# Softmax of the head stages: exponentials per head from PSUM with shift and sum on ScalarE, and another order of the work

### Which function is being tuned?

```python
scores = jnp.einsum('bhqd,bhkd->bhqk', q, k) * scale      # 64 x 64 for each batch and head
scores = jnp.where(mask, scores, -jnp.inf)                # causal, or causal with every fourth key left out
attn = jax.nn.softmax(scores, axis=-1)
out = jnp.einsum('bhqk,bhkd->bhqd', attn, v)
out = out.transpose(0, 2, 1, 3).reshape(b, s, H * D) @ W_o (+ bias)
```

### Which lines change?

- The class of the softmax: VectorE takes the maxima and multiplies only these (128x8) by minus the scale. ScalarE makes the exponentials straight from PSUM with that as bias, one instruction for each head pair (128x64, eight for a bank), and each also gives the sum of its row through `accum_out`. The subtraction and the sum on VectorE are gone. The banks of scores are now held until the exponentials are made.
- Small heads: scores alternate between banks 0, 1 and 4, 5, and the exponentials between two buffers; TensorE makes the scores of two pairs ahead, after the turn of the exponentials.
- Wide heads: the order of the steps changes on TensorE, ScalarE and VectorE. Scores of both batches alternate and use four 64x64 tiles instead of two; in batch 1 of each pair the two heads lie in exchanged halves of the partitions. The staging copies of the input rows are gone.
- All hardware loops of the three stages are unrolled.

Below, the removed lines stand only for the class of the softmax; those of the two stages are in the kernel above.

```diff
-class Softmax:
-    def __init__(self, nc, m, name, sb, scale):
-        self.nc, self.m, self.scale = nc, m, scale
-        self.less = sb("less", [P, 2, BANK])
-        self.exps, self.probsT = sb("exps", [P, HP, 2, S]), sb("probsT", [P, HP, P])
-        self.mx, self.sums, self.recip = (sb(n, [P, 2, HP]) for n in ("mx", "sums", "recip"))
+class HeadSoftmax:
+    def __init__(self, nc, m, name, sb, scale, depth):
+        self.nc, self.m, self.scale, self.depth = nc, m, scale, depth
+        self.exps, self.probsT = sb("exps", [P, depth, HP, 2, S]), sb("probsT", [P, HP, P])
+        self.mx, self.shift, self.sums, self.recip = (sb(n, [P, 2, 2, HP]) for n in ("mx", "shift", "sums", "recip"))
...
-    def less_max(self, dve, b, j, bank):
-        nc = self.nc
-        scores = self.by_head(self.m.ps[:, bank, :])
+    def maxima(self, dve, t, b, bank):
+        V, j, par = self.nc.vector, 2 * t + b, t % 2
         self.scores_ready.wait(dve, j + 1)
-        nc.vector.tensor_reduce(self.mx[:, b, :], scores, axis=AX.X, op=ALU.max).then_inc(self.mx_ready.sem, 1)
+        V.tensor_reduce(self.mx[:, par, b, :], self.m.ps[:, bank, :].rearrange("p (h k) -> p h k", k=S), axis=AX.X,
+                        op=ALU.max).then_inc(self.mx_ready.sem, 1)
         self.mx_ready.wait(dve, j + 1)
-        nc.vector.tensor_tensor(self.by_head(self.less[:, b, :]), scores,
-                                self.mx[:, b, :].unsqueeze(2).broadcast_to([P, HP, S]), ALU.subtract
-                                ).then_inc(self.less_ready.sem, 1)
-    def exp(self, act, b, j):
-        self.less_ready.wait(act, j + 1)
-        self.nc.scalar.activation(self.exps[:, :, b, :], self.by_head(self.less[:, b, :]), ACT.Exp, scale=self.scale
-                                  ).then_inc(self.exps_ready.sem, 1)
-    def sum(self, dve, b, j):
-        nc = self.nc
-        self.exps_ready.wait(dve, j + 1)
-        nc.vector.tensor_reduce(self.sums[:, b, :], self.exps[:, :, b, :], axis=AX.X, op=ALU.add
-                                ).then_inc(self.sums_ready.sem, 1)
-        self.sums_ready.wait(dve, j + 1)
-        nc.vector.reciprocal(self.recip[:, b, :], self.sums[:, b, :]).then_inc(self.recip_ready.sem, 1)
+        if t >= 2:
+            self.exps_ready.wait(dve, j - 3)
+        V.tensor_scalar(self.shift[:, par, b, :], self.mx[:, par, b, :], -self.scale, None, ALU.mult
+                        ).then_inc(self.shift_ready.sem, 1)
+    def exp(self, act, t, b, bank):
+        j, par = 2 * t + b, t % 2
+        self.shift_ready.wait(act, j + 1)
+        if t >= 2:
+            self.recip_ready.wait(act, j - 3)
+        for h in range(HP):
+            ins = self.nc.scalar.activation(self.exps[:, t % self.depth, h, b, :],
+                                            self.m.ps[:, bank, h * S:(h + 1) * S], ACT.Exp, scale=self.scale,
+                                            bias=self.shift[:, par, b, h:h + 1],
+                                            accum_out=self.sums[:, par, b, h:h + 1])
+        ins.then_inc(self.exps_ready.sem, 1)
+    def reciprocals(self, dve, t, b):
+        self.exps_ready.wait(dve, 2 * t + b + 1)
+        self.nc.vector.reciprocal(self.recip[:, t % 2, b, :], self.sums[:, t % 2, b, :]
+                                  ).then_inc(self.recip_ready.sem, 1)
...
+        def bank(t, b):
+            return 4 * (t % 2) + b
...
+                def scores(t):
+                    for b in range(2):
+                        operands_ready.wait(pe, 4 * t + 2 * b + 2)
+                        if t >= 2:
+                            sm.exps_ready.wait(pe, 2 * t + b - 3)
+                        out = ps[:, bank(t, b), :]
+                        nc.tensor.matmul(out, m.ident_bf[:], mask_bf[:], start=True, stop=False)
+                        nc.tensor.matmul(out, q2[:, b].rearrange("p h i -> p (h i)"),
+                                         kb[:, b].rearrange("p h k -> p (h k)"), start=False, stop=True
+                                         ).then_inc(sm.scores_ready.sem, 1)
...
+                scores(0)
+                scores(1)
+                for t in range(PAIRS):
+                    turn_probs(t)
+                    if t + 2 < PAIRS:
+                        scores(t + 2)
+                    if t >= 1:
+                        turn_output(t - 1)
+                    values(t)
+                    if t >= 1:
+                        output(t - 1)
+                turn_output(PAIRS - 1)
+                output(PAIRS - 1)
...
+                def exp(t):
+                    if t >= 2:
+                        sm.turned.wait(act, 2 * (t - 1))
+                    for b in range(2):
+                        sm.exp(act, t, b, bank(t, b))
...
+                exp(0)
+                for t in range(PAIRS):
+                    copy_probs(t)
+                    if t >= 1:
+                        copy_output(t - 1)
+                    if t + 1 < PAIRS:
+                        exp(t + 1)
...
+                maxima(0)
+                maxima(1)
+                reciprocals(0)
+                for t in range(PAIRS):
+                    if t >= 1:
+                        divide(t - 1)
+                    if t >= 2:
+                        update(t - 2)
+                    if t + 2 < PAIRS:
+                        maxima(t + 2)
+                    if t + 1 < PAIRS:
+                        reciprocals(t + 1)
+                divide(PAIRS - 1)
+                update(PAIRS - 2)
+                update(PAIRS - 1)
...
+                def project(t, n):
+                    if t >= 1:
+                        pe.wait_ge(proj_used, 2 * (t - 1) + n + 1)
+                    if n == 0 and t >= 2:
+                        pe.wait_ge(v_copied, t - 1)
+                    for c in range(2):
+                        nc.tensor.matmul(ps[:, 2 * n + c, :], rows_of_pair(t), w[n][:, c * BANK:(c + 1) * BANK],
+                                         start=True, stop=False)
+                    for c in range(2):
+                        nc.tensor.matmul(ps[:, 2 * n + c, :], m.both[:], m.bqk_split[:, n, c * BANK:(c + 1) * BANK],
+                                         start=False, stop=True).then_inc(proj_ready, 1)
...
+                def turn(t, n):
+                    pe.wait_ge(rot_ready, 4 * t + 2 * n + 2)
+                    if n == 0 and t >= 1:
+                        sm.exps_ready.wait(pe, 2 * t)
...
+                def scores(t):
+                    pe.wait_ge(qkT_ready, 4 * t + 4)
+                    for b in range(2):
+                        nc.tensor.matmul(ps[:, 4 + b, :], m.ident_bf[:], m.causal_bf[:], start=True, stop=False)
+                    for hp in range(HP):
+                        for b in range(2):
+                            cols = slice(S * b, S * b + S)
+                            for h2 in range(2):
+                                rows, place = slice(S * h2, S * h2 + S), S * (h2 ^ b)
+                                ins = nc.tensor.matmul(ps[place:place + S, 4 + b, hp * S:(hp + 1) * S],
+                                                       qkT[rows, 0, hp, cols], qkT[rows, 1, hp, cols],
+                                                       start=False, stop=(hp == HP - 1))
+                            if hp == HP - 1:
+                                ins.then_inc(sm.scores_ready.sem, 1)
...
+                for t in range(PAIRS):
+                    if t + 1 < PAIRS:
+                        project(t + 1, 0)
+                    turn(t, 0)
+                    if t == 0:
+                        pe.wait_ge(bias_steps, 2)
+                    turn(t, 1)
+                    if t + 1 < PAIRS:
+                        project(t + 1, 1)
+                    if t >= 1:
+                        turn_probs(t - 1)
+                    scores(t)
+                    if t >= 1:
+                        values_product(t - 1)
+                    make_values(t)
+                    if t >= 1:
+                        output(t - 1)
...
+                def exp(t, b):
+                    if t >= 1:
+                        sm.probs_ready.wait(act, 2 * t + b - 1)
+                    sm.exp(act, t, b, 4 + b)
...
+                for t in range(PAIRS):
+                    copy_qk(t, 0)
+                    copy_qk(t, 1)
+                    if t >= 1:
+                        copy_turned(t - 1)
+                        copy_products(t - 1)
+                    exp(t, 0)
+                    copy_values(t)
+                    exp(t, 1)
...
+                for t in range(PAIRS):
+                    if t >= 2:
+                        attn_out(t - 2)
+                    sum_context(2 * t, 0, KT)
+                    if t + 1 < PAIRS:
+                        rope(t + 1, 0)
+                    measure_context(2 * t)
+                    sum_context(2 * t + 1, 0, KT // 2)
+                    if t + 1 < PAIRS:
+                        rope(t + 1, 1)
+                    for b in range(2):
```

(254 more changed lines are left out.)

323 lines of the change are left out of this document (63 added, 260 removed).

### Where does the old version spend its time?

One profiled execution on the slowest core, in us unless ns is written; L12 is line 12 of the kernel. 1 busy time (PEld: TensorE's weight loads), 2 busy tenths in 40 slices (PEclk: granted clock), 3 DMA queues, 4 the chain that ended last, 5 costly groups with the idle time before them and its releaser, 6 DMA issues. The chain is left out here.

```text
span 1243.2 us, 22158 instructions
## 1 busy us (share of the span) xinstructions
PE 1134.9 (91%) x7203; PEld 876.6 (71%) x7203; DVE 819.1 (66%) x1978; ACT 561.7 (45%) x967; POOL 580.1 (47%) x451
## 2 busy tenths in 40 slices
PE   6999999999999888998886999899999878979998
PEld 4667777777777456555554899778899754748897
DVE  5467777777776477799984677677888734940212
ACT  3587677677676123243341333353444322414331
POOL 5467667667666142356554122285566404311110
PEclk9899999999999898999997999899999979969999
DMA  6153312312210000132230111443444100010110
GB/s 130 40 146 82 66 40 51 68 40 51 68 40 1 0 1 0 41 80 60 59 80 18 32 40 41 103 85 92 110 121 115 27 1 0 1 51 17 52 34 17
DMA packets 115841, 65.38 MB, mean 53 GB/s; under 512 B 91356, under 2 KB 110920, under 8 KB 115784
## 3 DMA queue, kind: packets, MB, share of 16 engines
q1 hardware_dynamic: 115784, 64.62, 21.8%
HBM read 63.86 MB, written 0.52 MB: 52 GB/s over the span
## 5 line engine op out<-in xcount | busy, mean ns | idle before, releaser
L545 POOL TENSOR_TENSOR l_probs_low<-l_probs,l_probs_high 128x512 fp32r<-128x512 f32 x96 | 127.4, 1327 | 133.2 <-ACT l_probs L504 133.1
L2262 DVE SCALAR_TENSOR_TENSOR X<-ps,e_gate,X 128x128 f32<-128x128 f32 x328 | 88.6, 344 | 123.0 <-PE ps L2132 122.1
L503 ACT ACTIVATE l_probs_high<-ps 128x512 fp32r<-128x512 f32 (+1 forms) x208 | 124.7, 600 | 85.7 <-PE ps L398 84.3
L615 DVE TENSOR_REDUCE l_mx<-ps 128x1 fp32r<-128x1602 f32 x64 | 116.8, 1826 | 66.0 <-PE ps L375 66.0
L643 DVE TENSOR_TENSOR l_probs_low<-l_probs,l_probs_high 128x512 fp32r<-128x512 f32 (+1 forms) x112 | 118.1, 1060 | 27.9 <-ACT l_probs L504 27.7
L2186 ACT ACTIVATE e_hid<-ps,e_b 128x1024 f32<-128x1024 f32 x68 | 75.9, 1116 | 124.6 <-PE ps L2122 124.6
L2132 PEld LDWEIGHTS ps<-e_w,e_hid 128*128 128x128 f32 x1088 | 126.4, 193 | 5.9 <-issue 2.2
L2132 PE MATMUL ps<-e_w,e_hid 128*128 128x128 f32 x1088 | 128.2, 277 | 1.8 <-issue 1.8
L504 ACT ACTIVATE l_probs<-ps 128x512 f32<-128x512 f32 (+1 forms) x208 | 123.9, 596 | 0.0
L1607 POOL TENSOR_TENSOR l_krec<-l_n,nhalf 128x26 f32<-128x26 f32 x16 | 71.6, 4477 | 65.1 <-DVE l_n L1901 65.0
L2054 POOL CAST e_w_high<-e_w 128x128 fp32r<-128x128 f32 (+1 forms) x41 | 15.3, 374 | 164.2 <-DMA e_b<-in_b 146.6
(11 more groups left out here) (352 smaller groups left out, 2523.8 us busy)
## 6 DMA issues: line engine op xcount, KB each, us to landing
l_ctxT<-in_ctxT SPq DMA_DIRECT2D x32, 600.4 KB, 4.9
ctx_nat<-in_ctx SPq DMA_DIRECT2D x16, 576.0 KB
wide_context<-in_ctx SPq DMA_DIRECT2D x16, 576.0 KB
l_ctx<-in_ctx SPq DMA_DIRECT2D x16, 576.0 KB
e_w<-in_w SPq DMA_DIRECT2D x18, 256.0 KB, 3.0
e_w<-in_w SPq DMA_DIRECT2D x64, 64.0 KB, 1.8
X<-in_x SPq DMA_DIRECT2D x1, 512.0 KB, 4.2
wqC<-in_wqC SPq DMA_DIRECT2D x1, 512.0 KB
```

What stands on the lines that cost most here:

```text
L503: nc.scalar.activation(ph[0:r, s, :], score, ACT.Exp).then_inc(probs_high, 1)
L545: return nc.gpsimd.tensor_tensor(out, x, high, ALU.subtract)
L615: nc.vector.tensor_reduce(mx[:, b, r:r + 1], ps[:, MAXB:MAXB + 4, :].rearrange("p c n -> p (c n)")[:, 0:CTX + 1], axis=AX.X, op=ALU.max).t ...
L2262: V.scalar_tensor_tensor(out=m.X[:, tile, :], in0=ps[:, 4 + 2 * (i % 2) + tile // 4, (tile % 4) * P:(tile % 4 + 1) * P], scalar=gate[:, i ...
```

### What were the times without the change?

| | us |
|---|---|
| median of 3 runs | 1244.88 |
| the profiled execution, its own time | 1245.56 |
| its span | 1243.2 |
| busy in the span: TensorE, VectorE, ScalarE, GpSimd | 1134.9, 819.1, 561.7, 580.1 |
| first and last start of an exponential of the small heads (two stages, 32 instructions) | 446.2, 1087.3 |
| first and last start of an exponential of the wide heads (16 instructions) | 530.7, 650.1 |
| one exponential instruction of 128x512, small heads | 0.630 |
| two banks of turned exponentials copied by ScalarE, start to end | 1.07 |
| wide scores of one batch, two 64x64 tiles in use (L1192) | 1.15 |
| wide value product of two batches, four 64x64 tiles in use (L1217) | 1.16 |

### What was expected?

The prediction took a serial ring of waits between ScalarE and TensorE to bound the small heads, and another ring the wide heads. It summed 1245 + 55 - 4 = 1296 us and forecast 1295 us, range 1256 to 1345 us.

### Faster or slower?

Run time went up by 4.2%.

The changed kernel took 1295.91 us, the median of 4 runs (1292.69 to 1300.44); the kernel before took 1244.14 us in the runs beside it. The ratio is 1.0423, with a 95% interval of 1.0384 to 1.0462. The change makes the kernel slower by about 52 us.

The account below looks back on a forecast made before the run.

Parts of the forecast that it names:

- ScalarE's slack is spent, and VectorE's saved work buys nothing: Both head types: the change spends ScalarE's slack (2.60 and 6.75 us busy per pair) and takes 2.7 us per pair off VectorE.
- A short exponential costs 0.33 us: ScalarE, each pair: sixteen 64-column exponentials at an estimated 0.33 us each, with overlap and sum, 5.3 us for a pair.
- The ring through the turn of the output: Small heads: exponentials t+1 wait for the output copy of pair t-1, turned only after exponentials t's turn and pair t+2's scores.
- The rest of the ring is 4.2 us, with a lower clock as a mere chance: Small heads: about 4.2 us outside the exponentials, so 9.5 us a pair, +3.7 us; TensorE may also get a lower clock.
- The loss counts for 15 pairs: Small heads: the added 3.7 us for a pair counts over some 15 pairs of two stages, +55 us.
- The wide heads give 4 us back: Wide heads: cheaper four-tile scores and no late copy wait make a pair about 17.3 us, saving 4 us over 8 pairs.

### Why was the prediction right on the time, and which of its steps missed?

**The main cause.** The softmax of each 512-column bank went from one exponential of 0.63 us to eight of 64 columns, each followed by a read of its accumulator. Sixteen of these take about 4.85 us for a pair of batches in the small-heads stages. They stand on a ring of waits there: exponentials, turn, scores of the pair after next, turn of the output, copy, next exponentials. A pair went from 5.77 to 10.13 us and the two stages from 138.1 to 187.5 us, which is 49.3 of the 51.3 us by which the span grew. With the old arithmetic put back in these stages alone, in the new order, the kernel took 1258.35 us instead of 1295.91, and the two stages 147.8 us. With only the row sums left out, in all three stages, it took 1250.51 us, and the two stages 150.8 us.

**ScalarE's slack is spent, and VectorE's saved work buys nothing.** This was right. VectorE works 4.32 us of a small pair instead of 5.31, but the pair is 10.13 us long.

**A short exponential costs 0.33 us.** It costs 0.29 us from start to start, of which about 0.09 us is the read of the sum. The term was a little too large: 5.3 us for a pair, measured 4.85 us.

**The ring through the turn of the output.** This was right in kind: with that turn moved ahead of the scores, a pair fell to 6.93 us and the kernel to 1271.47 us. In that run the clock rose as well, so the fall is not the order's alone.

**The rest of the ring is 4.2 us, with a lower clock as a mere chance.** This size missed. The ring has 5.3 us beside the exponentials (10.13 less 4.85). TensorE waits 3.09 us in each pair, and in the 3.7 us behind the wait its granted clock is 0.54, so the turn of 1.06 us takes 1.96 and the scores stretch with it. With the wait filled by useless matmuls the clock stayed at 1.00, the pair took 8.46 us, and the kernel 1278.59 us. So at the full clock the rest of the ring is 3.6 us (8.46 less 4.85), less than forecast, and the lower clock adds 1.67 us for each pair. These belonged in the sum, which put them at nothing.

**The loss counts for 15 pairs.** This missed the other way and hid the step above. In a stage of 8 pairs, only four distances between outputs have the full 10 us. In the first stage the first output comes 8.3 us later than before (28.3 us into the stage instead of 20.1), the four full distances take 40.1 us instead of 23.1, and the last three outputs take 15.0 us instead of 15.7, as no exponentials are left to make. That gives 24.6 us for a stage, as much as 5.6 pairs at 4.36 us. The forecast of 55 us was 15 pairs at 3.7 us; the measured 49.3 us are about 11.3 pairs at 4.36 us. Some of it is not the exponentials' at all, as the last paragraph says.

**The wide heads give 4 us back.** They cost 1.1 us. The six distances between outputs shrank, from 103.7 to 100.8 us, a gain of 2.9 us, which is 0.5 us for each and what was forecast for a pair. But the first output came 2.5 us later into the stage, and the tail behind the last output but one grew from 10.2 to 11.6 us, with TensorE's granted clock at 0.55 before and 0.50 after. The 1.1 us themselves are within the scatter: in four profiled kernels with the same wide code, the changed one among them, the stage took 170.4, 171.0, 173.3 and 174.8 us. None of them is below the 169.35 us of before. With the old arithmetic in the new order the wide stage took 163.5 us, 5.8 us less than before, against 171.0 us in the same kernel with the short exponentials; with the short exponentials but without their row sums it took 159.5 us. So the rest of the change does bring what was asked of it, and it is the reading of the sums that takes it away.

**How much of the close number was luck.** The small heads were forecast 5.7 us too dear (55 against 49.3) and the wide heads 5.1 us too cheap (4 us won against 1.1 lost), and the two nearly cancel. With the measured 4.36 us for a pair the same 15 pairs would have given 65 us. The direction and the ring were understood; that 1295 and 1295.91 us lie so close was luck.

**What stays open.** The small-heads stages are 9.7 us longer than before even with the old arithmetic. That order and unrolled loops went together there and were not parted. The trace shows where the time lies, 8.9 us ahead of the first outputs and 6.2 us between the next, with 5.4 us won at the ends, and not which of the two makes it.

### What carries over to other kernels?

Before an engine with slack is given more and shorter instructions, draw the ring of waits that they stand on: ScalarE was idle for more than half of the time before, and yet 3.6 us more work of it for a pair cost 4.4 us. Judge a fused sum by the distance between starts with and without it, not by the work it saves on another engine: here sixteen reads cost ScalarE 1.5 us for a pair, and leaving them out won 45 us, TensorE's clock included. When a change makes TensorE wait in each round, look in the trace for the granted clock behind the wait (0.54 behind 3.09 us here), price the work there at that clock, and first ask whether some of TensorE's work can be moved into the wait.

### What did the runs show of the hardware that was not expected?

- A row sum from ScalarE's accumulator is an instruction of its own in the trace. Its record has 0.19 to 0.32 us, but it lengthens the distance between the starts of 64-column exponentials only from 0.20 to 0.29 us (medians of the kernel without the sums and of the changed one).
- Over a wait of 3.09 us TensorE's granted clock fell to 0.54 in the 3.7 us behind it; in the pairs without row sums (a wait of 1.63 us) and with the output turned first (0.94 us) it stayed at 1.00. Useless matmuls in the wait paid for themselves: about 16 us on the kernel.
- VectorE's multiplication of 128x8 maxima by a constant took 0.73 to 0.75 us in 28 of its 32 instructions in the small heads and 0.17 us in the other four. The trace tells them apart: each of the 28 starts while GpSimd multiplies the keys by their mask, and ends about 0.03 us after that instruction; the four run with GpSimd idle. These rows are of the changed kernel:

```profile
480.06 1.04 POOL L958 TENSOR_TENSOR a_kb<-kT,kmask 128x512 f32<-128x512 f32 x1
...
480.38 0.75 DVE L811 TENSOR_SCALAR a_shift<-a_mx 128x8 f32<-128x8 f32 x1
...
481.42 1.04 POOL L958 TENSOR_TENSOR a_kb<-kT,kmask 128x512 f32<-128x512 f32 x1
...
481.75 0.73 DVE L811 TENSOR_SCALAR a_shift<-a_mx 128x8 f32<-128x8 f32 x1
...
500.64 0.17 DVE L811 TENSOR_SCALAR a_shift<-a_mx 128x8 f32<-128x8 f32 x1
```

By this reading the short instruction waits for GpSimd's, and the wait stands in its record as its own length. The reduction of 128x512 scores right ahead of it kept its 0.68 us beside the same GpSimd work (481.04 to 481.72).
